# Three rotating PSUM bank pairs for row maxima and scores in a two-layer attention kernel

## The diff under test

The six banks become three pairs, taken in turn by row maxima and scores in the order in which PE's list has them. Use n of the ring waits until the reader of use n - 3 is done, which may be DVE or ACT; ACT and DVE look up the pair of each use in the same table. The first expert matmuls of the block now wait for all exponentials ahead of it too (before, the first multiplication with the down weights did). Behind the block, only the first use of banks 4 and 5 waits for the last expert output. The numbers of `MOVED1` are set anew for all five lists (PE's now moves the scores ahead by 0.6 of a step and the values back by 0.3). In the lists of the first half one entry of POOL, `('less', 0): 1.4`, is left out.

```diff
-MOVED = {'POOL': {'mul0': 0.8, ('qk', 2): 1.8, ('less', 0): 1.4, 'mul1': -1.1, ...
+MOVED = {'POOL': {'mul0': 0.8, ('qk', 2): 1.8, 'mul1': -1.1, ...
...
-MOVED1 = {'DVE': {'norm_first': -1.2, 'mix1': 2.5, 'sum_first': -3.0, 'mix_first': -2.9, 'stats_first': -1.6, 'route_first': -4.3, 'hilo_first': 4.1, 'mag_first': 1.1}, ..., 'PE': {'qk_first': 0.3, 'v_first': 0.6, 'oq_first': 0.8, 'route_first': -4.4, 'scores_first': 0.3, 'norm_first': -0.1, 'out_first': 1, 'v': 0.8, 'pv': 0.3}, ...
+MOVED1 = {'DVE': {'norm_first': -1.9, 'mix1': 2.2, 'sum_first': -3.0, 'mix_first': -2.3, 'stats_first': -1.7, 'route_first': -4.3, 'hilo_first': 6.0, 'mag_first': -0.7, 'sum1': 1}, ..., 'PE': {'qk_first': 0.3, 'v_first': 0.4, 'oq_first': 0.5, 'route_first': -4.5, 'scores_first': 0.3, 'norm_first': -0.1, 'out_first': 1.9, 'wo_first': 0.5, 'scores': -0.6, 'pv': 0.3, 'out': 1.3, 'wo': 1.1, 'v': -0.3}, ...
...
+def pairs_of_banks(plan):
+
+    uses = []
+    for what, *a in plan:
+        if what == "max" and a[1] % 2 == 0:
+            uses.append(("max", (STEPS * a[0] + a[1]) // 2))
+        elif what == "scores":
+            uses.append(("scores", 16 * a[0] + a[1]))
+    return uses
...
+        USES = pairs_of_banks(second)
+        TURN = {use: n for n, use in enumerate(USES)}
+        again = len(pairs_of_banks(second[:begin]))
+        pair_at = lambda what, k: 2 * (TURN[what, k] % 3)
...
+            def take_pair(what, k):
+                n = TURN[what, k]
+                if n >= 3:
+                    before, done = USES[n - 3]
+                    pe.wait_ge(sem["mx" if before == "max" else "ex"], done + 1)
+                if again <= n < again + 3 and n % 3 == 2:
+                    pe.wait_ge(sem["y1ev"], PAIRS)
+                return 2 * (n % 3)
...
-                if s >= 4 and par == 0:
-                    pe.wait_ge(sem["mx"], s // 2 - 1)
+                if par == 0:
+                    take_pair("max", s // 2)
...
-                signal(pe.matmul(PS[:, s % 4, :], QS[rows, ...
+                signal(pe.matmul(PS[:, pair_at("max", s // 2) + par, :], QS[rows, ...
...
-                if (u, i) == tuple(AFTER["scores"]):
-                    pe.wait_ge(sem["y1ev"], PAIRS)
+                at = take_pair("scores", 2 * m + half)
...
-                    if s >= 2 and a % 2 == 0:
-                        pe.wait_ge(sem["ex"], s // 2)
...
-                    signal(pe.matmul(PS[:, 4 + s % 2, :], KS[rows, ...
+                    signal(pe.matmul(PS[:, at + a % 2, :], KS[rows, ...
...
                     if q < 2:
                         pe.wait_ge(sem["mx"], BEFORE["max"] // 2)
+                        pe.wait_ge(sem["ex"], BEFORE["scores"])
...
-                if q == 0:
-                    pe.wait_ge(sem["ex"], BEFORE["scores"])
...
-                go("ex", P[:, m % 2, 2 * half:2 * half + 2, :], PS[:, 4:6, :], ACT.Exp, scale=HD1 ** -0.5)
+                at = pair_at("scores", 2 * m + half)
+                go("ex", P[:, m % 2, 2 * half:2 * half + 2, :], PS[:, at:at + 2, :], ACT.Exp, scale=HD1 ** -0.5)
...
+                        at = pair_at("max", s // 2)
                         go("mx", dve.tensor_reduce(MX[:, u % 2, t].rearrange("p (o h) -> p o h", o=2)[:, :, hp],
-                                                   PS[:, s % 4 - 1:s % 4 + 1, :], AX.X, ALU.max))
+                                                   PS[:, at:at + 2, :], AX.X, ALU.max))
```

More of the change, by code:

```diff
@@ L72 @@
 BLOCKS_AT = SEND_AT + 72
-MOVED = {'POOL': {'mul0': 0.8, ('qk', 2): 1.8, ('less', 0): 1.4, 'mul1': -1.1, ('qk', 0): -0.5, ('qk', 1): -0.3, 'send': -2.9}, 'DVE': {'yev': 0.4, ('window', 11): 0.2, ('window', 20): -0.2, 'act': 0.5, ('window', 10): -0.2, 'mul0': 1.0, ('qk', 0): 1.4, ('tail', 3): -1.5, ('less', 1): -1.3, 'mul1': -0.1, ('window', 9): -0.3, ('qk', 2): 1.3, ('less', 0): 1.3, ('window', 13): -0.1, 'route': -3}, 'PE': {'down_e': 1.2, ('tail', 6): -1.3, ('window', 10): 0.5, ('tail', 7): -0.5, ('window', 8): 1.1, 'sorted': -1.9, ('tail', 1): -0.7, ('tail', 0): -0.9, ('tail', 4): -0.6, ('window', 6): 0.7, ('pair', 0): -0.7, ('tail', 5): -1.1, ('pair', 1): 0.3, 'route': -2}, 'ACT': {('tail', 6): -0.9, ('window', 3): 1.3, 'sorted': -1.4, ('window', 12): 1.0, 'silu': 1.3, ('gate', 0): -0.5, ('window', 4): 0.4, ('tail', 4): 0.4}, 'plan': {'period': 9, 'step': 3, 'start': 1}, 'SP': {('window', 14): 3.7, ('pair', 0): 4.2, 'yev': 5.4}}
+MOVED = {'POOL': {'mul0': 0.8, ('qk', 2): 1.8, 'mul1': -1.1, ('qk', 0): -0.5, ('qk', 1): -0.3, 'send': -2.9}, 'DVE': {'yev': 0.4, ('window', 11): 0.2, ('window', 20): -0.2, 'act': 0.5, ('window', 10): -0.2, 'mul0': 1.0, ('qk', 0): 1.4, ('tail', 3): -1.5, ('less', 1): -1.3, 'mul1': -0.1, ('window', 9): -0.3, ('qk', 2): 1.3, ('less', 0): 1.3, ('window', 13): -0.1, 'route': -3}, 'PE': {'down_e': 1.2, ('tail', 6): -1.3, ('window', 10): 0.5, ('tail', 7): -0.5, ('window', 8): 1.1, 'sorted': -1.9, ('tail', 1): -0.7, ('tail', 0): -0.9, ('tail', 4): -0.6, ('window', 6): 0.7, ('pair', 0): -0.7, ('tail', 5): -1.1, ('pair', 1): 0.3, 'route': -2}, 'ACT': {('tail', 6): -0.9, ('window', 3): 1.3, 'sorted': -1.4, ('window', 12): 1.0, 'silu': 1.3, ('gate', 0): -0.5, ('window', 4): 0.4, ('tail', 4): 0.4}, 'plan': {'period': 9, 'step': 3, 'start': 1}, 'SP': {('window', 14): 3.7, ('pair', 0): 4.2, 'yev': 5.4}}
 def plan0(engine):
@@ L121, in plan0 @@
     return out + [item for _, item in sorted(timed, key=lambda t: t[0])]
-MOVED1 = {'DVE': {'norm_first': -1.2, 'mix1': 2.5, 'sum_first': -3.0, 'mix_first': -2.9, 'stats_first': -1.6, 'route_first': -4.3, 'hilo_first': 4.1, 'mag_first': 1.1}, 'POOL': {'hilo_first': 3.7, 'hilo': 3.4, 'get_first': -3.2, 'mag_first': 3.3, 'send_first': 1.7}, 'ACT': {'qkev_first': 0.8, 'sum1': 2.3, 'sum_first': -2.0, 'ln': -0.9, 'vev_first': 0.9, 'ln_first': -1.6, 'exp_first': 0.3, 'route_first': -4.8, 'exp': -1.1, 'scores_first': 0.3, 'woev_first': 1.1, 'oe_first': 0.1, 'outev_first': 0.3}, 'PE': {'qk_first': 0.3, 'v_first': 0.6, 'oq_first': 0.8, 'route_first': -4.4, 'scores_first': 0.3, 'norm_first': -0.1, 'out_first': 1, 'v': 0.8, 'pv': 0.3}, 'SP': {'mix1': 2.0, 'stack': -2.6, 'stack_first': 4.3}}
+MOVED1 = {'DVE': {'norm_first': -1.9, 'mix1': 2.2, 'sum_first': -3.0, 'mix_first': -2.3, 'stats_first': -1.7, 'route_first': -4.3, 'hilo_first': 6.0, 'mag_first': -0.7, 'sum1': 1}, 'POOL': {'hilo_first': 1.4, 'hilo': 1.3, 'get_first': -1.9, 'mag_first': 3.2, 'send_first': 1.4}, 'ACT': {'qkev_first': 0.8, 'sum1': 2.3, 'sum_first': -1.9, 'ln': -2.5, 'vev_first': 0.9, 'ln_first': -1.3, 'exp_first': 0.3, 'route_first': -5.0, 'exp': -1.3, 'scores_first': 0.2, 'outev_first': 0.2, 'hilo': 0.5, 'woev': 2.1, 'hilo_first': 0.1}, 'PE': {'qk_first': 0.3, 'v_first': 0.4, 'oq_first': 0.5, 'route_first': -4.5, 'scores_first': 0.3, 'norm_first': -0.1, 'out_first': 1.9, 'wo_first': 0.5, 'scores': -0.6, 'pv': 0.3, 'out': 1.3, 'wo': 1.1, 'v': -0.3}, 'SP': {'mix1': 1.6, 'stack': -3.9, 'stack_first': 6.3, 'w2_first': 0.4}}
 def plan1(engine):
@@ L428, in build @@
         begin = second.index(("h1", 0))
-        end = second.index(("down", PARTS - 1))
         BEFORE = {w: sum(item[0] == w for item in second[:begin]) for w in ("max", "scores")}
-        AFTER = {w: next(item for item in second[end:] if item[0] == w)[1:] for w in ("max", "scores")}
+        USES = pairs_of_banks(second)
+        TURN = {use: n for n, use in enumerate(USES)}
+        again = len(pairs_of_banks(second[:begin]))
+        pair_at = lambda what, k: 2 * (TURN[what, k] % 3)
         ntok = lambda ap: ap.rearrange("p (t f) -> p t f", t=NT)
@@ L865, in row_max @@
                     pe.wait_ge(sem[f"stk{u % 3}"], 16 * 12 * (u // 3 + 1))
-                if s >= 4 and par == 0:
-                    pe.wait_ge(sem["mx"], s // 2 - 1)
+                if par == 0:
+                    take_pair("max", s // 2)
                 rows = slice(64 * par, 64 * par + MROW)
-                signal(pe.matmul(PS[:, s % 4, :], QS[rows, u % 3, hp, 128 * t:128 * t + 128], KS[rows, u % 3, hp, :],
+                signal(pe.matmul(PS[:, pair_at("max", s // 2) + par, :], QS[rows, u % 3, hp, 128 * t:128 * t + 128], KS[rows, u % 3, hp, :],
                                  start=True, stop=True), "ms")
@@ L898, in scores @@
                     pe.wait_ge(sem[f"mst{u % 3}"], 16 * 4 * (u // 3 + 1))
-                if (u, i) == tuple(AFTER["scores"]):
-                    pe.wait_ge(sem["y1ev"], PAIRS)
+                at = take_pair("scores", 2 * m + half)
                 for a in range(2 * half, 2 * half + 2):
-                    s = 4 * m + a
-                    if s >= 2 and a % 2 == 0:
-                        pe.wait_ge(sem["ex"], s // 2)
                     rows = slice(64 * (a % 2), 64 * (a % 2) + MROW + 2)
                     hp = 2 * g + a // 2
-                    signal(pe.matmul(PS[:, 4 + s % 2, :], KS[rows, u % 3, hp, 128 * k:128 * k + 128], QS[rows, u % 3, hp, :],
```

(1 more changed line is left out.)

## The program it belongs to

```python
def _L1_attn_ref(x, wq, wk, wv, wo, pope_bias):
    ...
    q_mag = jax.nn.softplus(q)
    k_mag = jax.nn.softplus(k)
    ...
    q_embed = jnp.stack([q_mag * jnp.cos(qp), q_mag * jnp.sin(qp)], axis=-1).reshape(B_, H, S_, 2 * D)
    k_embed = jnp.stack([k_mag * jnp.cos(kp), k_mag * jnp.sin(kp)], axis=-1).reshape(B_, H, S_, 2 * D)
    scores = jnp.einsum('bhsd,bhtd->bhst', q_embed, k_embed) / D ** 0.5
    attn = jax.nn.softmax(scores, axis=-1)
    out = jnp.einsum('bhst,bhtd->bhsd', attn, v)
    out = out.transpose(0, 2, 1, 3).reshape(B_, S_, C)
    return jnp.einsum('bsc,oc->bso', out, wo)

xn = _layernorm(x, axis=-1)
s = _L1_attn_ref(xn, ...)
g = _silu(_L1_ffn_ref(xn, ...))
x = x + s * g
```

## Where the time went without the edit

| what | value |
|---|---|
| time, median of 3 runs | 1289.41 us (1289.05 to 1289.57) |
| profiled execution: own time, span of the trace | 1291.49 us, 1289.7 us |
| busy over the span: PE, DVE, ACT, POOL | 932.0, 846.9, 713.7, 615.5 us |
| 560 to 870 us (attention, ahead of the expert block): PE, DVE, ACT busy | 233.48, 213.10, 209.93 of 310 us |
| 870 to 1050 us (mostly the expert block): PE, DVE, ACT busy | 171.12, 112.32, 104.28 of 180 us |
| 1050 to 1245 us (attention, behind the block): PE, DVE, ACT busy | 155.13, 145.52, 136.97 of 195 us |
| granted PE clock in these three stretches | 0.86, 0.99, 0.91 |

### One profiled run, no edit

The page is one execution under the profiler, slowest core; times in us unless marked ns, Lnnn a source line. Parts: engine busy times, 40 slices in busy tenths (PEclk is TensorE's granted clock), DMA queues, the critical chain, the costliest instruction groups (busy, mean ns, idle before and its releaser), DMA issues.

```text
span 1289.7 us, 16812 instructions
## 1 busy us (share of the span) xinstructions
PE 932.0 (72%) x5540; PEld 513.0 (40%) x5540; DVE 846.9 (66%) x1347; ACT 713.7 (55%) x1057; POOL 615.5 (48%) x600
## 2 busy tenths in 40 slices
PE   5385368978777336477767877778999977778874
PEld 5132234544444212132323322225999932323231
DVE  6578286677675535976687774755666677966851
ACT  3132246655544241567764767676555557676674
POOL 7367727666654263243620656654444445606220
PEclk7588689889889765577887798999999997998999
DMA  7615235555544136314213251636777542544500
GB/s 249 247 41 131 83 99 156 156 126 140 132 134 130 41 64 83 56 28 66 46 22 50 45 110 35 119 96 132 226 226 219 184 87 47 101 58 67 75 23 12
DMA packets 90645, 133.45 MB, mean 103 GB/s; under 512 B 14910, under 2 KB 54079, under 8 KB 90559
## 3 DMA queue, kind: packets, MB, share of 16 engines
q1 hardware_dynamic: 81886, 114.80, 37.2%
q0 software_dynamic: 8192, 16.79, 5.3%
q10 hardware_dynamic: 480, 0.79, 0.5%
HBM read 55.71 MB, written 33.03 MB: 69 GB/s over the span
## 4 chain that ended last, share of the span: by engine, by line
PE 33%; ACT 12%; DVE 9%; issue 5%; DMA 3%; SPq 2%; POOL 2%; ACTq 0%; DVEq 0%; POOLq 0%
ACT P L999 8%; PE PS L889 7%; PE PS L932 6%; PE PS L907 6%; PE PS L951 4%; PE PS L869 3%; DVE MX L1771 3%; PE PS L855 2%; DMA KS<-MAG 2%; SPq L522 2%; PE PS L689 1%; PE PS L694 1%; ACT MAG L999 1%; POOL A L1327 1%; PE PS L914 1%
## 5 line engine op out<-in xcount | busy, mean ns | idle before, releaser
L1771 DVE TENSOR_REDUCE MX<-PS 128x2 f32<-128x1024 f32 x256 | 308.5, 1223 | 131.3 <-PE PS L869 125.4
L999 ACT ACTIVATE P<-PS 128x1024 f32<-128x1024 f32 x256 | 261.9, 1023 | 154.1 <-PE PS L907 150.4
L907 PE MATMUL PS<-QS,KS 64*128 64x512 f32 x512 | 131.9, 511 | 93.4 <-ACT P L999 91.2
L869 PE MATMUL PS<-KS,QS 62*128 62x512 f32 x512 | 132.3, 515 | 44.8 <-DVE MX L1771 33.7
L889 PE MATMUL PS<-P,V 128*32 128x512 f32 x1024 | 158.5, 695 | 1.3 <-ACT P L999 1.1
L907 PEld LDWEIGHTS PS<-QS,KS 64*128 64x128 f32 x512 | 53.0, 202 | 208.4 <-ACT P L999 165.0
L1327 POOL DMA_INDIRECT A<-Y1D,POS x64 | 61.9, 967 | 98.7 <-DVE A L1501 67.8
L869 PEld LDWEIGHTS PS<-KS,QS 62*128 62x128 f32 x512 | 55.2, 213 | 129.0 <-DVE MX L1771 66.8
L788 PE MATMUL PS<-XST,WB 128*128 128x512 f32 x184 | 91.4, 622 | 0.0
L1295 POOL DMA_INDIRECT XS0D<-XN,POS x64 | 65.4, 1022 | 42.7 <-issue 42.7
L1346 POOL DMA_INDIRECT XS1D<-XN,POS x64 | 61.6, 962 | 48.7 <-DVE MX L1771 38.4
(11 more groups left out here) (230 smaller groups left out, 2103.2 us busy)
## 6 DMA issues: line engine op xcount, KB each, us to landing
XN<-in_w SPq DMA_DIRECT2D x40, 352.0 KB, 3.5
WS<-WD SPq DMA_DIRECT2D x56, 210.0 KB
QS<-EH SPq DMA_DIRECT2D x64, 128.0 KB
KS<-EH SPq DMA_DIRECT2D x60, 128.0 KB
WB<-in_wb SPq DMA_DIRECT2D x23, 322.0 KB, 3.4
XS<-XS0D SPq DMA_DIRECT2D x23, 256.0 KB, 4.4
Y0D<-YE SPq DMA_DIRECT2D x23, 256.0 KB, 3.3
XS<-XS1D SPq DMA_DIRECT2D x20, 256.0 KB, 4.0
```

Source lines behind the costliest of these rows:

```text
L869: signal(pe.matmul(PS[:, s % 4, :], QS[rows, u % 3, hp, 128 * t:128 * t + 128], KS[rows, u % 3, hp, :], start=True, stop=True), "ms")
L907: signal(pe.matmul(PS[:, 4 + s % 2, :], KS[rows, u % 3, hp, 128 * k:128 * k + 128], QS[rows, u % 3, hp, :], start=True, stop=True), "st")
L999: act.activation(*a, **k).then_inc(sem[name], 1)
L1771: go("mx", dve.tensor_reduce(MX[:, u % 2, t].rearrange("p (o h) -> p o h", o=2)[:, :, hp], PS[:, s % 4 - 1:s % 4 + 1, :], AX.X, ALU.max))
```

## Timing with the edit

The kernel now needs 2.6% less time.

The changed kernel takes 1256.5 us (median of three runs, 1254.01 to 1257.13) against 1289.41 us: a ratio of 0.9742, with an interval of 0.9712 to 0.9772, that is 32.9 us less. The profiled execution of after is the fastest of the three: 1254.01 us, with a span of 1252.2 us.

A forecast was written before the change was run, and what follows sets the result against it. The prediction saw PE and ACT waiting on each other over one pair of score banks. Gains of 38 and 4 us, against costs of 8 and about 1 us, gave 33 us less: 1256 us, range 1230 to 1284 us.

The forecast's parts named there:

- The mechanism: Ahead of the expert block: no engine full; PE waits 62.3 us for the exponential, ACT 76.5 us for the scores.
- The sharing: In both attention stretches: scores gain a second pair in effect; row maxima lose half a pair of slack, costing 8 us.
- the order tables: Reset instruction orders, with the one entry of the first half: taken as zero within 8 us.
- the gain of the ring: Both attention stretches: about half of PE's 77.0 us of waits for the exponential comes back, 38 us, plus 4 us at the end.
- 4 us at the end: At the end, where only scores use the three shared pairs: some 4 us gained.
- the long ones: PE's long stalls behind an exponential, where ACT is busy with the embedding: they stay; no separate size given.
- the rival of the prediction: DVE's long routing and combining stretches stop scores sooner and idle ACT; first half slightly worse; about 1296 us; slower 0.12.
- The earlier wait for the exponentials at the head of the expert block: At the head of the expert block: the earlier wait for the exponentials costs about 1 us.
- The entry left out of the first half: POOL's list in the first half: taken, together with the reset order tables, as zero within 8 us.

## Looking back

### Why the prediction was right in its total and wrong in two of its terms

The time, 1256.5 us, lies within a microsecond of the forecast of 1256 us. The forecast took all 33 us from the ring and none from the new order table. The runs divide it otherwise: 20 us from the ring alone and 12 to 13 us from the order. Two errors cancel, so it is luck that the total came so close.

**The mechanism.** The prediction said that the stretch was bound by a handshake, PE and ACT each waiting for the other over the one pair of score banks, and not by a busy engine. This was right. With the new banks, PE's busy time ahead of the expert block stays (292 and 289 us), the granted clock too (0.81 and 0.82), and the stretch shortens from 397.5 to 375.2 us. With the changed kernel held to one outstanding pair of scores the time was 1309.9 us, 53 us more.

**The sharing.** The prediction said that alternating uses of three pairs give the scores a second pair at the price of half a pair for the row maxima, and put that price at 8 us of waits for the reduction. In the changed kernel PE's waits for the reduction rose from 33.7 to 41.5 us, which is that price. But it holds only with the new order: with the ring and the old order they rose to 14.8 + 11.6 + 38.6 = 65.0 us. That the sum got the right price while it gave the order tables no worth was luck. Sharing still beat the fixed split: with two pairs fixed for the scores and one for the maxima, in the new order, the kernel took 1321.7 us, as PE then waited 91.3 us for reductions ahead of the block alone. The reduction and the exponential kept their durations (1223 ns, and 1023 against 1022 ns) although they now read from changing banks at the same time. The Trainium skill, page "PSUM — Partial Sum Buffer", section "Specifications (TRN2)", quotes that ScalarE and VectorE can access PSUM in parallel at full bandwidth as long as there is no bank collision; the trace agrees: in the changed kernel 196 of the 256 reductions overlap an exponential in time and take 1223 ns on average, the other 60 take 1222 ns.

**First wrong term: the gain of the ring, 38 us from the waits and 4 us at the end.** The prediction took half of all waits of scores for the exponential, 77.0 us, in both stretches of attention, and expected the long ones to stay. The windows it read were shorter than the stretches, which hold 91.2 us of them. With the ring, PE's waits for the exponential fell by more than half, to 36.8 us, and the longest from 7.6 to 2.8 us. Yet the ring gave back less time than the prediction took for it: with the ring and the old order table the kernel took 1268.3 us against 1288.8 us, a ratio of 0.9849 (0.9832 to 0.9866), so the ring alone is worth 20 us and not 33. In the traces all of it lies ahead of the expert block (397.5 to 373.9 us). Behind the block it was worth nothing (237.0 to 237.8 us): there the scores stood right behind the row maxima in PE's list and waited 38.6 us for reductions. This is a coupling to DVE as the rival of the prediction had it, but not mainly by its long stretches of other work: the wait is spread over 38 stalls of 1.0 us on average, of which the longest took 7.0 us, and one reduction takes 1.22 us. The rows before had a sign of it: behind the block the row maxima already waited longer for the reduction (15.5 us) than the scores for the exponential (14.7 us), and the prediction read the 15.5 us as slack. In the end part of that stretch, from the last row maximum to the last score, the ring gave 7 us (33.4 to 26.4 us), not 4, and the rest of the stretch lost 8.

**Second wrong term: the order tables, taken as zero within 8 us.** Without the ring the new table cost 0.4% (1295.7 against 1288.8 us). With the ring it brought 12 us (1268.3 to 1256.5 us), in the traces some 13 us in the stretch behind the block (237.8 to 224.5 us). One entry is enough: with the ring, the old table and only the scores moved ahead by 0.6 of a step, which puts the multiplication with the values between the row maxima and the scores, the kernel took 1254.1 us, ratio 0.9707 (0.9659 to 0.9755), which overlaps that of the full change. Why that entry gains is shown only in part. The scores' wait for the reduction fell from 38.6 to 17.8 us, but PE's idle time in the stretch only from 51.2 to 46.0 us; the other 12 us are busy time of PE, at a granted clock of 0.89 without the entry and 0.95 with it, and no run tells whether the order caused that. With the scores ahead but the values still behind them, the wait for the reduction was 16.5 us, the exponentials waited 41.3 us for the multiplication with the values to release their SBUF buffer, and the kernel took 1261.7 us. With the values ahead of the scores but the scores not moved ahead, ACT ran out of scores, and the kernel took 1284.3 us; that edit also moved the scores behind other work of the same step, so how much the missing lead alone costs stays open.

**Small terms.** The earlier wait for the exponentials at the head of the expert block, put at 1 us, does not show: in both traces the first expert matmul follows the matmul before it without a listed wait, and the block takes 149.0 us. The entry left out of the first half was not run by itself. Up to the first row maximum the kernels with it left out took 485.2 to 491.6 us, and those with it 489.5 and 490.3 us, so no effect can be told.

So the main cause is the ring, which lets PE write scores while the exponential of the last pair runs: 20 of the 33 us. The other 12 to 13 us come with the new order of PE's list behind the block, and only together with the ring; by how much through fewer waits and by how much through PE's clock stays open.

### What to carry to other kernels

Where two engines wait for each other by turns over one buffer, look at the waits of both, and look for a buffer that a neighbour needs less than it has; sharing it in turn can beat a fixed split, as it beat both that were run here (1289.4 and 1321.7 against 1256.5 us). A shared ring also joins its users' waits, so the order of the list has to be looked at again in every stretch: a new wait that is covered in one stretch may fall between adjacent instructions in another. When a change brings a mechanism and a new ordering together, price the ordering given the mechanism, and not as noise.

### What the runs showed that was not expected

The effect of the order table changes its sign with the banks: 0.4% slower without the ring, about 1% faster with it. And a fix of one wait may lengthen another: with the ring, moving the values between row maxima and scores, and with them the scores behind some other work, cut PE's wait for the reduction from 38.6 to 22.5 us, and ACT's wait for scores rose from 72.2 to 86.4 us.
